# Gated cross attention with a mixture of experts: tiles of 128 tokens, an unrolled reordered program, and one product in plain fp32

## The chip, the core and the metric

The kernel runs on one core of a Trainium2 chip. The core has five engines that each run their own instructions in program order and wait for each other by semaphores: PE (matmuls), DVE (vector), ACT (scalar functions), POOL (general vector) and SP (here only the issue of DMAs). The metric is the time of one execution on the device in microseconds (us); lower is better.

## The reference

There are 32 batches of 112 tokens of width 256 (x) and a context of 375 rows of width 256 for each. All is fp32. With e the layer norm of x, the first half computes an attention and a product of features:

```python
Sim = (e @ w1)[:, :, None] + (ctx @ w2)[:, None, :] + einsum('bid,bjd->bij', e * w3, ctx) + b_sim
A = softmax(Sim, axis=2);  hq = A @ ctx
Batt = softmax(max(Sim, axis=2), axis=1);  hc = einsum('bi,bid->bd', Batt, e)
x = x + tanh(g_xattn) * (concat([e, hq, e * hq, e * hc]) @ W_qv + b_qv)
```

The second half is a mixture of 8 experts, of which each token takes the two with the largest gate values. The product with every expert is computed and weighted (zero for six of them):

```python
h = layernorm(x);  gate = softmax(h @ Wg);  top_val, top_idx = top_k(gate, 2)
x = x + tanh(g_ffn) * sum(top_w * (h @ We)[top_idx])
```

## The kernel before

One batch of 112 tokens is one tile, and the work of three batches overlaps in one step: attention of batch s, features and layer norm of batch s-1, experts of batch s-2. `run_steps` emits the first steps unrolled, then a loop whose body is two steps, then the last steps unrolled. Every engine runs its part of a step in the order written out by hand; semaphores tie them.

Large products that need precision are split: an operand is rounded to fp32r (`_hi`), the rest is subtracted (`_lo`), and three fp32r passes replace one fp32 product (`split_product`, line 296). An expert unit is the product of a tile with two experts, 512 columns, two halves of the contraction, six passes; a tile has four units. The two products with rows of W_qv (for hq and f = e*hq) and the product of e with the combined weight wp = W_e + hc * W_ehc are split too and add up in one PSUM bank (bank_t): 18 passes. For the latter ACT copies wp into wp_hi (L468), DVE computes wp_lo and eT_hi (L645, L641) and POOL eT_lo (L661).

PE's order in a step is: scores (L332), the 18 passes, a unit, the transpose of the row maxima m (L355), the transposes of a_norm (L361), a unit, the transposes of h (L367), the gate logits (L375), attention times context (L386), the broadcast of the batch attention (L391), the transposes of the next e (L397), two units. DVE's order is: the maximum over the scores (L522), statistics of the next x, a_norm (L539), x2 (L544, the row of x after the first half) and its statistics, the maximum over m (L559), expert unit 0, h (L567), e (L572), the eight small operations of the gate (L596 to L621), hc (L627), wp (L633), f and its split. ACT takes exponentials, copies out of PSUM and expert units 1 to 3; POOL takes the low parts, the inverse square root (L679) and the sum of the expert parts. SP loads x, the context in two layouts (cT and c_in), and stores the result, all on one queue.

Of the kernel before, what the change touches and what calls it, by code (L numbers as in the profile page):

```python
# [17 lines left out]
def gated_cross_attention_moe(nc, x, ctx_kv, ctx_kv_t, g_xattn, g_ffn, w_sim, b_sim, w_qv, b_qv, w_gate, w_exp, out):  # L18
# [9 lines left out]
    assert L <= P and SP * CT == S and SP <= P and UNITS == 4 and NF == 4 * KD and B % 2 == 0  # L28

    ctx = ExitStack()  # L30
    with ctx:
# [6 lines left out]

# [4 lines left out]
        gates = sb("gates", [L, 2])  # L43
        tg = sb("tg", [L, 2])
# [48 lines left out]
        wp_hi = sb("wp_hi", [P, KD, D], F32R)  # L93
        wp_lo = sb("wp_lo", [P, KD, D], F32R)
        x2 = [sb(f"x2_{p}", [L, D]) for p in range(2)]
        h = sb("h", [L, D])
        hT = sb("hT", [P, KD, L])
        hT_hi = [sb(f"hT_hi{p}", [P, KD, L], F32R) for p in range(2)]
        hT_lo = [sb(f"hT_lo{p}", [P, KD, L], F32R) for p in range(2)]
        lg = sb("lg", [L, E])  # L100
        top = sb("top", [L, 8])
        top_idx = sb("top_idx", [L, 8], U32)
        top_idxf = sb("top_idxf", [L, 2])
        ntop = sb("ntop", [L, 1])
        top_exp = sb("top_exp", [L, 8])
        lg_sum = sb("lg_sum", [L, 1])
        top_pair = sb("top_pair", [L, 1])
        gate_den = sb("gate_den", [L, 1])
        gate_rinv = sb("gate_rinv", [L, 1])
        gate_w = sb("gate_w", [L, 2])  # L110
        w_first = sb("w_first", [L, E])
        w_second = sb("w_second", [L, E])
        w8 = [sb(f"w8_{p}", [L, E]) for p in range(2)]
        o_dve = [sb(f"o_dve{p}", [L, D]) for p in range(2)]
        o_act = [sb(f"o_act{p}", [L, E - 2, D]) for p in range(2)]
        o_pair = sb("o_pair", [L, 2, D])

# [4 lines left out]
        bank_e = bank("bank_e")  # L122
        bank_s = bank("bank_s")
        bank_t = bank("bank_t")
        bank_h = bank("bank_h")
        bank_m = [bank("bank_m0"), bank("bank_m1")]

# [5 lines left out]
        s_x = [sem(f"s_x{p}") for p in range(2)]  # L133
        s_c = [sem(f"s_c{p}") for p in range(2)]
        s_out = [sem(f"s_out{p}") for p in range(2)]
        s_ident = sem("s_ident")
        s_iota = sem("s_iota")
# [4 lines left out]
        s_wexp_lo = [sem(f"s_wexp_lo{u}") for u in range(UNITS)]  # L142
        s_dve = sem("s_dve")
        s_stats = [sem(f"s_stats{n}") for n in range(2)]
        s_mv = [sem(f"s_mv{n}") for n in range(2)]
        s_veps = sem("s_veps")
        s_rstd = sem("s_rstd")
# [12 lines left out]
        s_mT_tr = sem("s_mT_tr")  # L160
        s_m_nmax = sem("s_m_nmax")
# [5 lines left out]
        s_batt_exp = sem("s_batt_exp")  # L167
        s_batt_rinv = sem("s_batt_rinv")
        s_hq_av = sem("s_hq_av")
        s_hqb_mm = sem("s_hqb_mm")  # L170
        s_hqb = sem("s_hqb")
        s_hc = sem("s_hc")
        s_hq_hi = sem("s_hq_hi")
# [5 lines left out]
        s_wp_hi = sem("s_wp_hi")  # L179
        s_wp_lo = sem("s_wp_lo")  # L180
        s_qv = sem("s_qv")
        s_x2 = sem("s_x2")
        s_h = sem("s_h")
# [4 lines left out]
        s_lg_mm = sem("s_lg_mm")  # L188
        s_top = sem("s_top")
        s_top_idx = sem("s_top_idx")  # L190
        s_ntop = sem("s_ntop")
# [3 lines left out]
        s_unit = [sem(f"s_unit{u}") for u in range(UNITS)]  # L195
# [5 lines left out]
        GATE_LINKS = 6  # L201
        LOOP = (2, B // 2 - 1)

        def exists(i, p, d):

            return not isinstance(i, int) or 0 <= 2 * i + p + d < B

        def is_step(i, p, s):

            return isinstance(i, int) and 2 * i + p == s  # L210

        def upto(i, p, d):

            return i * 2 + (p + d + 1)

        def slot_upto(i, p, d):

            return i + ((p + d) // 2 + 1)

        def wait(eng, s, n):  # L220

            if not isinstance(n, int) or n > 0:
                eng.wait_ge(s, n)

        def run_steps(eng, step):

            for i in range(-1, LOOP[0]):
                for p in range(2):
                    step(i, p)
            with eng.Fori(*LOOP) as i:  # L230
                step(i, 0)
                step(i, 1)
            for i in range(LOOP[1], LOOP[1] + 3):
                for p in range(2):
                    step(i, p)

        block = ctx.enter_context(nc.Block())
# [3 lines left out]


        @block.sync
        def _(sp):
            def load_x(b, p):
                sp.dma_start(x_in[p][:, :], x[b, :, :]).then_inc(s_x[p], 16)

            def load_c(b, p):

                sp.dma_start(c_in[p][:, :, :], ctx_kv[b, :, :].rearrange("(q t) d -> q t d", t=CT)).then_inc(s_c[p], 16)  # L250

            def load_cT(b, p):
                sp.dma_start(cT[p][:, :, :], ctx_kv_t[b, :, :].rearrange("(k q) j -> q k j", q=P)).then_inc(s_cT[p], 16)

            with nc.allow_non_contiguous_dma("small weights as columns"):
                load_x(0, 0)
                load_cT(0, 0)
                load_c(0, 0)
                sp.dma_start(wsim_cols[:, :], w_sim.rearrange("(j q) -> q j", q=P)).then_inc(s_wsim, 16)
                load_x(1, 1)  # L260
                sp.dma_start(gates[:, 0:1], g_xattn.partition_broadcast(L)).then_inc(s_small, 16)
                sp.dma_start(gates[:, 1:2], g_ffn.partition_broadcast(L)).then_inc(s_small, 16)
# [3 lines left out]
                sp.dma_start(wg[:, :, :], w_gate.rearrange("(k q) e -> q k e", q=P)).then_inc(s_small, 16)  # L266
            sp.dma_start(wqv[:, :, :], w_qv.rearrange("(k q) n -> q k n", q=P)).then_inc(s_wqv, 16)
            load_cT(1, 1)
            load_c(1, 1)
# [3 lines left out]
            def step(i, p):  # L273
                if exists(i, p, 0) and exists(i, p, 2):
                    sp.wait_ge(s_e, upto(i, p, 0))
                    sp.wait_ge(s_xb, upto(i, p, 0))
                    load_x(i * 2 + (p + 2), p)
                    sp.wait_ge(s_sim, upto(i, p, 0))
                    load_cT(i * 2 + (p + 2), p)
                    wait(sp, s_hq_av, upto(i, p, 0))  # L280
                    load_c(i * 2 + (p + 2), p)
                if exists(i, p, -3):
                    sp.wait_ge(s_o, upto(i, p, -3))
                    sp.dma_start(out[i * 2 + (p - 3), :, :], o_dve[1 - p][:, :]).then_inc(s_out[1 - p], 16)

            run_steps(sp, step)
            for p in range(2):
                sp.wait_ge(s_out[p], 16 * (B // 2))


        @block.tensor
        def _(pe):
            def split_product(dst, lhs, rhs, first, last):

# [4 lines left out]
            def experts(i, p, u):  # L299

                if not exists(i, p, -2):
                    return
                earlier = upto(i, p, -3)
                if u == 0:
# [433 lines left out]
```

## Time and profile before

| what | value |
|---|---|
| time, median of 3 runs | 457.24 us (456.86 to 457.52) |
| time of the profiled execution | 457.02 us |
| its span, first to last instruction | 455.2 us |
| busy: PE / DVE / ACT / POOL | 413.2 / 380.5 / 213.0 / 296.8 us |
| one steady step | 12.95 us |
| DMA | 35.44 MB, mean 78 GB/s |

A busy share is the time in which an engine has an instruction in flight; matmuls overlap each other, so a row's length can be longer than the distance to the next. The chain of waits is the better guide to what a piece costs: it gives each piece only the time that it adds. The granted clock (PEclk) is 1.00 in the windows from 45 us on until the end of the work and lower before.

### The profile page before, as it was taken

To read this page: it belongs to the slowest core of one execution; us is meant where nothing else is said; L and a number is where in the kernel's file an instruction comes from. 1 tells how busy PE (TensorE), PEld (TensorE's weight loads), DVE (VectorE), ACT (ScalarE), POOL (GpSimd) and SP (SyncE) were. 2 spreads that over 40 slices of the span, in tenths; PEclk is the share of its full clock that TensorE was granted. 3 is DMA by queue.
4 is the path that set the end of the run, shared out by engine and by line. 5 is a ranking of instruction groups with operands and counts; after the bars stand their busy time and mean duration, and the time that the engine had idled before them with its cause. 6 is when DMAs were issued, how large, how long until landed. Compare 5 with 4: busy or idle time off the path is not lost.

```text
span 455.2 us, 8982 instructions
## 1 busy us (share of the span) xinstructions
PE 413.2 (91%) x2304; PEld 318.4 (70%) x2304; DVE 380.5 (84%) x1417; ACT 213.0 (47%) x614; POOL 296.8 (65%) x372
## 2 busy tenths in 40 slices
PE   2658999999999999999999999999999999999984
PEld 1446677777777777787777777877777777777762
DVE  1769888988899889988898889888898898888761
ACT  2333444545555445455554444555544454555332
POOL 1346477766666777666667776666667767666666
PEclk9985999999999999999999999999999999999999
DMA  5942112322212222222122222222222222210000
GB/s 148 295 132 63 50 59 76 89 88 88 77 64 72 66 72 87 88 88 87 56 76 62 72 86 88 88 88 58 79 62 74 78 88 88 88 44 12 10 10 22
DMA packets 25883, 35.44 MB, mean 78 GB/s; under 512 B 3216, under 2 KB 21872, under 8 KB 25872
## 3 DMA queue, kind: packets, MB, share of 16 engines
q1 hardware_dynamic: 25872, 35.31, 26.1%
q8 instruction: 5, 0.08, 0.1%
q14 instruction: 6, 0.05, 0.0%
HBM read 31.63 MB, written 3.67 MB: 78 GB/s over the span
## 4 chain that ended last, share of the span: by engine, by line
PE 75%; DVE 7%; POOL 5%; ACT 4%; DMA 3%; issue 3%; SPq 2%; POOLq 0%; DVEq 0%
PE bank_m L296 33%; PE bank_t L296 12%; PE bank_h L386 8%; PE bank_s L332 7%; PE bank_s L375 5%; DMA wexp<-in_L_ffn_We 3%; PE bank_e L367 3%; ACT hT L441 2%; PE bank_h L391 2%; PE bank_e L397 2%; PE bank_t L361 2%; POOL o_pair L671 1%; DVE h L567 1%; DVE wp L633 1%; POOL rstd L679 1%
## 5 line engine op out<-in xcount | busy, mean ns | idle before, releaser
L296 PE MATMUL bank_m<-wexp_hi,hT_hi 128*112 128x512 f32 x256 | 105.4, 412 | 0.0
L296 PE MATMUL bank_m<-wexp_hi,hT_lo 128*112 128x512 f32 x256 | 101.0, 395 | 0.0
L296 PE MATMUL bank_m<-wexp_lo,hT_hi 128*112 128x512 f32 x256 | 100.6, 393 | 0.0
L416 ACT ACTIVATE o_act<-bank_m,w 112x256 f32<-112x256 f32 x192 | 80.5, 472 | 15.8 <-PE bank_m L296 15.8
L661 POOL TENSOR_TENSOR hq_lo<-hqb,hq_hi 128x224 fp32r<-128x224 f32 x32 | 27.0, 845 | 73.2 <-DVE hq_hi L630 73.2
L661 POOL TENSOR_TENSOR f_lo<-f,f_hi 128x224 fp32r<-128x224 f32 x32 | 39.3, 1227 | 31.2 <-DVE f_hi L638 31.2
L296 PEld LDWEIGHTS bank_m<-wexp_lo,hT_hi 128*112 128x112 f32 x256 | 44.8, 175 | 14.9
L332 PE MATMUL bank_s<-cT,qT 128*112 128x375 f32 x128 | 49.8, 514 | 5.2 <-ACT qT L458 5.2
L296 PEld LDWEIGHTS bank_m<-wexp_hi,hT_hi 128*112 128x112 f32 x256 | 44.9, 175 | 9.8 <-issue 0.2
L296 PEld LDWEIGHTS bank_m<-wexp_hi,hT_lo 128*112 128x112 f32 x256 | 44.8, 175 | 9.3
L386 PE MATMUL bank_h<-aT,c_in 125*128 125x112 f32 x384 | 50.7, 284 | 0.5 <-ACT aT L438 0.5
L435 ACT ACTIVATE batt<-bank_h,m_nmax 1x112 f32<-1x112 f32 x32 | 11.1, 346 | 82.4 <-DVE m_nmax L559 82.4
L386 PEld LDWEIGHTS bank_h<-aT,c_in 125*128 125x128 f32 x384 | 47.9, 201 | 0.8 <-ACT aT L438 0.8
L671 POOL TENSOR_TENSOR o_pair<-o_act 112x512 f32<-112x512 f32 x32 | 41.2, 1287 | 3.0 <-ACT o_act L416 3.0
L633 DVE SCALAR_TENSOR_TENSOR wp<-wqv,hc 128x256 f32<-128x256 f32 x64 | 41.4, 688 | 0.0
L332 PEld LDWEIGHTS bank_s<-cT,qT 128*112 128x112 f32 x128 | 23.6, 187 | 19.5 <-ACT qT L458 6.2
L661 POOL TENSOR_TENSOR hT_lo<-hT,hT_hi 128x224 fp32r<-128x224 f32 x32 | 24.4, 764 | 19.0 <-DVE hT_hi L582 19.0
L375 PE MATMUL bank_s<-wg,hT 128*112 128x112 f32 x128 | 21.1, 288 | 13.9 <-ACT hT L441 13.9
L567 DVE TENSOR_SCALAR h<-x,mv,rstd 112x256 f32<-112x256 f32 x32 | 27.4, 855 | 5.4 <-POOL rstd L679 4.5
L429 ACT ACTIVATE a_exp<-bank_s,nmax 112x375 f32<-112x375 f32 x32 | 18.4, 574 | 27.5 <-DVE nmax L522 27.5
L679 POOL TENSOR_TENSOR rstd<-veps,neghalf 112x2 f32<-112x2 f32 x34 | 23.8, 700 | 10.8 <-DVE veps L556 10.8
L441 ACT COPY hT<-bank_e 128x224 f32<-128x224 f32 x32 | 11.0, 345 | 41.7 <-PE bank_e L367 41.7
(100 smaller groups left out, 1034.2 us busy)
## 6 DMA issues: line engine op xcount, KB each, us to landing
cT<-in_ctx_t SPq DMA_DIRECT2D x32, 375.0 KB, 3.1
c_in<-in_ctx SPq DMA_DIRECT2D x32, 375.0 KB
x_in<-in_x SPq DMA_DIRECT2D x32, 112.0 KB, 4.8
out_x<-o_dve SPq DMA_DIRECT2D x32, 112.0 KB, 5.2
wexp<-in_L_ffn_We SPq DMA_DIRECT2D x2, 1024.0 KB, 14.4
wqv<-in_L_xattn_W_qv SPq DMA_DIRECT2D x1, 1024.0 KB, 8.3
w_rows<-in_L_xattn_w_sim SPq DMA_DIRECT2D x1, 112.0 KB, 4.8
bqv_rows<-in_L_xattn_b_qv SPq DMA_DIRECT2D x1, 112.0 KB, 5.0
```

The lines of the kernel that those rows point to most:

```text
L296: mm = pe.matmul(dst, lhs[a], rhs[b], start=first and n == 0, stop=last and n == 2)
L332: mm = pe.matmul(bank_s[0:L, 0:S], qT[:, k, :], cT[p][:, k, :], start=k == 0, stop=k == KD - 1)
L375: mm = pe.matmul(bank_s[0:L, 0:14 * E], hT[:, k, :], wg[:, k, :].unsqueeze(1).to_broadcast([P, 14, E]), start=k == 0, stop=k == KD - 1)
L386: mm = pe.matmul(bank_h[:, k * L:(k + 1) * L], c_in[p][:, t, k * P:(k + 1) * P], aT[:, t, :], start=t == 0, stop=t == CT - 1)
L416: ins = act.activation(o_act[p][:, 2 * (u - 1) + j, :], bank_m[u % 2][0:L, j * D:(j + 1) * D], ACT.Copy, scale=w8[p][:, 2 * u + j:2 * u + ...
L429: act.activation(a_exp[:, :], bank_s[0:L, 0:S], ACT.Exp, bias=nmax[:, 0:1], accum_out=a_sum[:, 0:1]).then_inc(s_exp, 1)
L441: act.copy(hT[:, :, :], bank_e[:, 0:KD * L].rearrange("q (k l) -> q k l", k=KD)).then_inc(s_hT, 1)
L567: dve.tensor_scalar(h[:, :], x2[q][:, :], mv[:, 1, 0:1], rstd[:, 1:2], ALU.subtract, ALU.mult).then_inc(s_h, 1)
L633: ins = dve.scalar_tensor_tensor(out=wp[:, k, :], in0=wqv[:, 3 * KD + k, :], scalar=hc[:, k:k + 1], in1=wqv[:, k, :], op0=ALU.mult, op1=AL ...
L661: pool.tensor_tensor(dst, src, high.bitcast(F32), ALU.subtract).then_inc(done, 1)
L671: pool.tensor_tensor(o_pair[:, :, :], pair[:, :, 0, :], pair[:, :, 1, :], ALU.add).then_inc(s_o_pair, 1)
L679: pool.tensor_tensor(rstd[:, :], veps[:, :], neghalf[:, :], ALU.pow).then_inc(s_rstd, 1)
```

## The change

The program has no loop any more: it is written out for steps -2 to 34. The second half works on 28 tiles of 128 tokens instead of 32 of 112. The rows of x2 of one batch go from `x2` into tiles `xt` by DMAs inside SBUF (`repack`, 56 in all), and the layer norm, the gate, the experts and the output work on these tiles. A tile's front (h, its transposes, the gate logits, the two largest) stands two steps after its last batch; the gate's arithmetic is done for two tiles at once (`GROUPS`, with single tiles at both ends), and a tile's units come at the earliest one step after its group: `units_of` deals out four units to even and three to odd steps, fewer where none are ready, eight to step 32, in four places (`slot`). Units begin in step 4; steps 6 and 11 hold one and two, steps 31 to 34 hold 3, 8, 6 and 4. Unit 0 of a tile (all units of the last tile) is taken out of PSUM by DVE, which adds it into `xt`; the others by ACT as before.

The product of e and wp is two plain fp32 matmuls, so wp_hi, wp_lo, eT_hi and eT_lo are gone. hc is no longer a sum on DVE over a broadcast row: PE turns the batch attention into a column and multiplies e by it. a_norm and e are computed on ACT, and hq_hi too. The statistics of x are taken for two batches at once in even steps. DVE alone computes the low parts of the expert weights, ACT the high ones, at the end of steps 1, 2 and 3. The gate logits have 8 moving columns instead of 112.

```diff
+    GROUPS = [1, 1] + [2] * 12 + [1, 1]
...
+    front = {last_batch(t) + 2: t for t in range(NT)}
...
+    for n in range(UNITS * NT):
+        t, u = divmod(n, UNITS)
+        gated = last_batch(group_start[group_of[t]] + GROUPS[group_of[t]] - 1) + 2
+        step = max(step, gated + 1)
+        while len(units_of[step]) >= (4 - step % 2 if step < B else 8 if step < LAST else UNITS * NT):
+            step += 1
+        units_of[step].append((t, u))
...
+    def by_dve(t, u):
+        return u == 0 or t == NT - 1
...
+            def repack(b):
+                sp.wait_ge(s_x2, b + 1)
+                for t, at, first, n in pieces(b):
+                    if t >= TR:
+                        sp.wait_ge(s_out[t % TR], 16 * (t // TR))
+                    sp.dma_start(xt[t % TR][at:at + n, :], x2[b % XR][first:first + n, :]).then_inc(s_xt[t % TR], 16)
...
-                    parts = [((hq_hi, hq_lo), (wqv_hi, wqv_lo), 0, (s_hq_hi, s_hq_lo)),
-                             ((f_hi, f_lo), (wqv_hi, wqv_lo), KD, (s_f_hi, s_f_lo)),
-                             ((eT_hi[q], eT_lo[q]), (wp_hi, wp_lo), 0, (s_eT_hi, s_eT_lo, s_wp_hi, s_wp_lo))]
...
+                slot(s, 0)
+                if has(s):
+                    pe.wait_ge(s_a, s + 1)
+                    wait(pe, s_aT, s)
+                    wait(pe, s_hT, sum(1 for f_ in front if f_ < s))
+                    for i in range(CT):
+                        mm = pe.transpose(bank_t[0:SP, i * L:(i + 1) * L], a_norm[:, i * SP:(i + 1) * SP], ident[0:L, 0:L])
...
+                    pe.wait_ge(s_wp, b + 1)
+                    for k in range(KD):
+                        mm = pe.matmul(bank_q[0:L, 0:D], eT[b % 2][:, k, :], wp[:, k, :], start=False, stop=k == KD - 1)
...
+                    pe.wait_ge(s_batt_rinv, s + 1)
+                    pe.matmul(bank_r[0:L, M_COL:M_COL + 1], batt[0:1, :], batt_rinv[0:1, s:s + 1],
+                              start=True, stop=True).then_inc(s_col_mm, 1)
...
+                    pe.wait_ge(s_col, s + 1)
+                    for k in range(KD):
+                        mm = pe.matmul(bank_r[:, HC_COL + k:HC_COL + k + 1], e[s % 3][:, k * P:(k + 1) * P],
+                                       batt_col[:, s:s + 1], start=True, stop=True)
...
+                    act.wait_ge(s_rinv, s + 1)
+                    wait(act, s_aT_tr, s)
+                    act.activation(a_norm[:, :], a_exp[:, :], ACT.Copy, scale=a_rinv[:, s:s + 1]).then_inc(s_a, 1)
...
+                    act.activation(e[b % 3][:, :], x_in[b % 4][:, :], ACT.Identity, scale=rstd1[:, b:b + 1],
+                                   bias=shift1[:, b:b + 1]).then_inc(s_e, 1)
...
-                    act.copy(wp_hi[:, :, :], wp[:, :, :]).then_inc(s_wp_hi, 1)
...
+                    dve.tensor_copy(hc[:, s, :], bank_r[:, HC_COL:HC_COL + KD]).then_inc(s_hc, 1)
...
+                    dve.max(top[:, t, :], bank_s[:, 0:E]).then_inc(s_top, 1)
+                    dve.wait_ge(s_top, t + 1)
+                    dve.max_index(top_idx[:, t, :], top[:, t, :], bank_s[:, 0:E]).then_inc(s_idx, 1)
+                if s in group_end_steps:
+                    if t == 0:
+                        dve.wait_ge(s_iota, 1)
+                    dve.wait_ge(s_idx, t + 1)
+                    gate_top(group_end_steps[s])
+                if s + 1 in front and s < B:
+                    stats_tile(front[s + 1])
+                slot(s, 2)
+                if s in group_end_steps:
+                    gate_weights(group_end_steps[s])
+                slot(s, 3)
...
-                    dve.tensor_scalar(a_norm[:, :], a_exp[:, :], a_rinv[:, 0:1], None, ALU.mult).then_inc(s_a, 1)
```

On PE, this is the part of a steady step of before between its second and its third expert unit (bank_e, bank_s, bank_h are PSUM banks, wg the gate weights):

```order
L367 MATMUL bank_e<-ident,h 128x112 x2
L375 MATMUL bank_s<-wg,hT 112x112 x2
L386 MATMUL bank_h<-aT,c_in 128x112 x6
L391 MATMUL bank_h<-batt,batt_rinv 128x112
L397 MATMUL bank_e<-ident,e 128x112 x2
```

And this is the part of a step of the changed program (step 14) between its first and its second unit; bank_q holds the sum of the feature products, bank_r the columns:

```order
L412 MATMUL bank_t<-ident,a_norm 125x112 x3
L416 MATMUL bank_r<-ident,m 1x112
L422 MATMUL bank_q<-wp,eT 112x256 x2
L430 MATMUL bank_h<-aT,c_in 128x112 x6
L434 MATMUL bank_r<-batt_rinv,batt 112x1
L441 MATMUL bank_t<-ident,h 128x128 x2
L449 MATMUL bank_e<-ident,e 128x112 x2
```

The transposes of a_norm and m, the product with wp and attention times context now follow each other, with the batch column (L434) behind them and ahead of the transposes of h and e; the logits moved behind the second unit.

On DVE, these are the last operations of a steady step of before, up to the next maximum over the scores:

```order
L630 CAST hq_hi<-hqb 128x224
L633 SCALAR_TENSOR_TENSOR wp<-wqv,hc 128x256 x2
L636 TENSOR_TENSOR f<-eT,hqb 128x224
L638 CAST f_hi<-f 128x224
L641 CAST eT_hi<-eT 128x224
L645 TENSOR_TENSOR wp_lo<-wp,wp_hi 128x512
L522 TENSOR_REDUCE nmax<-bank_s 112x1
```

These are the last ones of a step of the changed program in which a gate group ends (xt is a tile, hot the one-hot of the two chosen experts, w their weights):

```order
L597 TENSOR_TENSOR hot<-iota,top_idxf 128x32
L585 BN_STATS stats<-xt 128x6
L587 BN_AGGR mv<-stats 128x2
L589 TENSOR_SCALAR veps<-mv 128x1
L605 TENSOR_REDUCE lg_sum<-top_exp 128x2
L606 TENSOR_TENSOR top_pair<-top_exp 128x2
L608 SCALAR_TENSOR_TENSOR gate_den<-lg_sum,top_pair 128x2
L611 RECIPROCAL gate_rinv<-gate_den 128x2
L613 SCALAR_TENSOR_TENSOR gate_w<-top_exp,tg,gate_rinv 128x4
L617 TENSOR_TENSOR hot_w<-hot,gate_w 128x32
L621 TENSOR_TENSOR w<-hot_w 128x16
L627 TENSOR_REDUCE nmax<-bank_s 112x1
```

The next maximum over the scores now stands behind the statistics of a tile and, where a group ends, behind the seven operations of the gate; ahead of these rows stand the copy of hc, wp, the two largest logits and their index.

## Rows read from the trace of the kernel before

**Rows 1.** Page, part 1: busy us (share of the span) and instructions.

```profile
PE 413.2 (91%) x2304; PEld 318.4 (70%) x2304; DVE 380.5 (84%) x1417; ACT 213.0 (47%) x614; POOL 296.8 (65%) x372
```

**Rows 2.** Chain of waits, one steady step: start us, us, what.

```profile
300.01 2.79 PE bank_m L296 x12
302.81 1.26 PE bank_s L332 x4
304.07 2.11 PE bank_t L296 x18
306.18 1.40 PE bank_m L296 x6
307.58 0.10 PE bank_h L355
307.68 0.33 PE bank_t L361 x3
...
309.40 0.42 PE bank_e L367 x2
...
309.84 0.35 ACT hT L441
...
310.24 0.65 PE bank_s L375 x4
310.88 1.34 PE bank_h L386 x12
312.22 0.40 PE bank_h L391 x2
312.62 0.34 PE bank_e L397 x2
```

**Rows 3.** Timeline of DVE, same step: start us, us, engine, line, operation, idle before.

```profile
301.08 1.29 DVE L633 SCALAR_TENSOR_TENSOR wp<-wqv,hc 128x256 f32<-128x256 f32 x2
...
304.11 0.55 DVE L522 TENSOR_REDUCE nmax<-bank_s 112x1 f32<-112x375 f32 x1 [0.34 <-PE bank_s L332]
...
305.65 0.72 DVE L539 TENSOR_SCALAR a_norm<-a_exp,a_rinv 112x375 f32<-112x375 f32 x1
...
311.00 0.17 DVE L597 MAX8 top<-bank_s 112x8 f32<-112x8 f32 x1
...
311.34 0.16 DVE L600 FIND_INDEX8 top_idx<-top,lg 112x8 uint32<-112x8 f32 x1
311.82 0.23 DVE L602 TENSOR_TENSOR top_pair<-top_exp 112x1 f32<-112x1 f32 x1 [0.32 <-ACT top_exp L446]
...
313.37 0.17 DVE L621 TENSOR_TENSOR w<-w_first,w_second 112x8 f32<-112x8 f32 x1
```

**Rows 4.** Groups of instructions by form: busy us, mean ns, idle before.

```profile
L567 DVE TENSOR_SCALAR h<-x,mv,rstd 112x256 f32<-112x256 f32 x32 | 27.4, 855 | 5.4 <-POOL rstd L679 4.5
...
L429 ACT ACTIVATE a_exp<-bank_s,nmax 112x375 f32<-112x375 f32 x32 | 18.4, 574 | 27.5 <-DVE nmax L522 27.5
...
L572 DVE TENSOR_SCALAR e<-x_in,mv,rstd 112x256 f32<-112x256 f32 x32 | 17.8, 558 | 1.6 <-POOL rstd L679 1.6
...
L544 DVE SCALAR_TENSOR_TENSOR x<-bank_t,tg,xb 112x256 f32<-112x256 f32 x32 | 15.1, 472 | 2.3 <-PE bank_t L296 2.3
...
L547 DVE BATCH_NORM_STATS2 stats<-x 112x6 f32<-112x256 f32 x32 | 13.7, 427 | 1.1
```

**Rows 5.** Timeline of PE, scores of steps 1 and 3.

```profile
21.26 2.84 PE L332 MATMUL bank_s<-cT,qT 128*112 128x375 f32 x4 [1.12 <-ACT qT L458]
...
56.31 1.43 PE L332 MATMUL bank_s<-cT,qT 128*112 128x375 f32 x4
```

**Rows 6.** Chain of waits, head.

```profile
11.05 15.56 DMA wexp<-in_L_ffn_We
```

**Rows 7.** Page, part 6: issues, KB each, us to landing.

```profile
out_x<-o_dve SPq DMA_DIRECT2D x32, 112.0 KB, 5.2
```

**Rows 8.** Windows: PE, PEld, DVE, ACT, POOL busy, granted clock, DMA share, GB/s.

```profile
30.00:45.00 15.00, 9.90 (x38) 7.32 (x37) 13.37 (x37) 5.31 (x15) 9.50 (x9) 0.54 0.16 47
```

More of the change, by code:

```diff
@@ L194, in gated_cross_attention_moe @@
         s_w8 = sem("s_w8")
-        s_unit = [sem(f"s_unit{u}") for u in range(UNITS)]
+        s_unit = sem("s_unit")
         s_o_dve = sem("s_o_dve")
@@ L199, in gated_cross_attention_moe @@
         s_o = sem("s_o")
[L201 to L218, printed above, removed]
+        GATE = 8
         def wait(eng, s, n):
-            if not isinstance(n, int) or n > 0:
+            if n > 0:
@@ L223, in wait, with has @@
                 eng.wait_ge(s, n)
[L225 to L237, printed above, removed]
+        def has(b):
+            return 0 <= b < B
         def unit_weights(u):
@@ new lines, in _ @@
+            pe.wait_ge(s_ident, 1)
+            for s in STEPS:
+                t = front.get(s, -1)
+                if has(s):
+                    pe.wait_ge(s_qT, s + 1)
+                    pe.wait_ge(s_cT[s % 2], 16 * (s // 2 + 1))
+                    wait(pe, s_exp, s)
+                    wait(pe, s_idx, sum(1 for f_ in front if f_ < s))
+                    for k in range(KD):
+                        mm = pe.matmul(bank_s[0:L, 0:S], qT[:, k, :], cT[s % 2][:, k, :], start=k == 0, stop=k == KD - 1)
@@ new lines, in slot @@
+            def slot(s, place):
+                for t, u in units(s, place):
+                    if by_dve(t, u):
+                        continue
+                    n = UNITS * t + u
+                    act.wait_ge(s_unit, n + 1)
+                    if u == 1:
+                        act.wait_ge(s_w8, group_of[t] + 1)
+                        wait(act, s_o, t - 1)
+                    for j in range(2):
+                        ins = act.activation(o_act[t % 2][:, 2 * (u - 1) + j, :], bank_m[n % 2][:, j * D:(j + 1) * D], ACT.Copy,
+                                             scale=w8[:, t, 2 * u + j:2 * u + j + 1])
+                    ins.then_inc(s_unit_act, 1)
@@ L485, in _, with slot @@
         def _(dve):
-            dve.memset(mv[:, :, :], 1.0).then_inc(s_dve, 1)
-            dve.wait_ge(s_dve, 1)
-            def weights(i, p):
-                if is_step(i, p, -1):
+            def slot(s, place):
+                for t, u in units(s, place):
+                    if not by_dve(t, u):
+                        continue
+                    n = UNITS * t + u
+                    dve.wait_ge(s_unit, n + 1)
+                    dve.wait_ge(s_w8, group_of[t] + 1)
+                    for j in range(2):
+                        if u or j:
+                            dve.wait_ge(s_o_dve, dve_adds(t, u) - 2 + j)
+                        dve.scalar_tensor_tensor(out=xt[t % TR][:, :], in0=bank_m[n % 2][:, j * D:(j + 1) * D],
+                                                 scalar=w8[:, t, 2 * u + j:2 * u + j + 1], in1=xt[t % TR][:, :],
+                                                 op0=ALU.mult, op1=ALU.add).then_inc(s_o_dve, 1)
@@ L710, in _, with slot @@
-            run_steps(pool, step)
+            def slot(s, place):
+                for t, u in units(s, place):
+                    link = 4 * t
+                    if u == 3 and t < NT - 1:
+                        pool.wait_ge(s_unit_act, 3 * t + 2)
+                        wait(pool, s_o, t)
+                        pair = o_act[t % 2][:, 0:4, :].rearrange("l (u j) d -> l u j d", j=2)
+                        pool.tensor_tensor(o_pair[:, :, :], pair[:, :, 0, :], pair[:, :, 1, :], ALU.add).then_inc(s_o_pair, 1)
+                        pool.wait_ge(s_o_pair, link + 1)
+                        pool.tensor_tensor(o_pair[:, 0, :], o_pair[:, 0, :], o_pair[:, 1, :], ALU.add).then_inc(s_o_pair, 1)
+                    if u == 0 and t > 0:
+                        finish(t - 1)
```

881 lines of the change are left out of this document (457 added, 424 removed).

## The prediction

> **What bounds the kernel now.** I read the busy shares first, then the chain of waits over one steady step, then DVE in order of time, and last the head. PE is busy 91% of the span and DVE 84% [rows 1]. The reader is to see in the chain that the path stays on PE: a step repeats every 12.95 us (from 300.01 to the end of the last row, 312.62+0.34), and all of it is PE's work in PE's order but for 0.35 us in which PE waits for ACT's copy of hT [rows 2]. So in the steady part a step costs the sum of its PE pieces. DVE runs close behind: its maximum over the scores starts as the scores end (304.07 and 304.11) [rows 2, 3]. Steady steps run from the scores of step 3 (56.31) [rows 5] to step 31; 28 periods of 12.95 later that is 418.9, and 36.3 of the 455.2 us follow. So: head 56.3, 28 steps, tail 36.3.
>
> **The change on PE, per step.** Passes of unchanged size keep their rates: scores 1.26, the two split products with W_qv 12 of the 18 passes of 2.11, so 1.41, transposes of a_norm 0.33, of m 0.10, attention times context 1.34, transposes of e 0.34 [rows 2].
> The product of e and the combined weight goes from 6 split passes (0.70) to 2 plain fp32 matmuls. The scores are two plain fp32 matmuls of 375 columns in 1.26 [rows 2], so 256 columns cost 0.86: 0.16 dearer on PE. Its splitting (wp_hi on ACT, wp_lo and eT_hi on DVE, eT_lo on POOL) goes; all of it stood beside PE, so this pays PE nothing and frees DVE.
> New small matmuls: the batt column replaces a 0.40 broadcast [rows 2]; it has one moving column for 112, so 0.22 (two passes at 1.34/12 each) to 0.40, and I take 0.30. The product for hc has four passes, at least 0.45 at that pace and at most the 0.65 of the four gate passes [rows 2]; I take 0.47. The batt column also waits: x2 (0.47) [rows 4] now stands on DVE ahead of the maximum over m, and maximum, exponential and reciprocal follow. On 375 columns these three take 1.54 (304.11 to 305.65) [rows 3], on 112 about 1.0 by estimate, so the column is ready 1.6 after the product ends, and the 1.34 product hides all but 0.2 with issue. A step without tiles: 1.26+1.41+0.86+0.33+0.10+1.34+0.34+0.30+0.47+0.20 = 6.6.
> A tile adds transposes of h (0.35, as those of e) and gate logits with 8 columns for 112 (0.45 to 0.65, I take 0.50): 0.85. The copy of hT now has a unit of experts beside it, so that wait goes.
> Expert units stay at six passes of 512 columns, 1.40 each [rows 2]; 128 tokens ride on the same columns. There are 28x4 = 112 for 32x4 = 128, a saving of 22.4.
> Units start in step 4 for step 2 and run 4 in even and 3 in odd steps, so 91 lie in steps 4 to 30 and 21 after them; of the tiles' fronts 24 lie there. PE alone: 27x6.6 + 24x0.85 + 91x1.40 = 326, or 12.07 a step.
>
> **What is late next.** DVE stands in program order, so I follow one round from one maximum over the scores to the next. The maximum to the start of a_norm takes 1.54 [rows 3]; a_norm itself moves to ACT, where I price it as the exponential on the same tile, 0.57 [rows 4]: 2.15 with a handover. Then PE: 0.33+0.10+0.86+1.34+0.50+0.35+0.34, a unit 1.40, hc 0.47: 5.7. Then DVE's tail before the next maximum: copying hc 0.25, wp 1.25 [rows 3], maximum and index 0.5 (311.00 to 311.50) [rows 3], statistics of the next tile 0.85 (0.43 plus two small ones and waits) [rows 4], together 2.85; where a gate group ends also 0.5 for its one-hot part and 1.6 for seven dependent small operations, bounded by the eight of before, 1.72 from 311.82 to 313.54 [rows 3]: 5.0. One tile eviction (two of 0.47 [rows 4]) adds 0.95 where it falls in the last two slots.
> The round is 10.7 without and 12.85 with a gate group. PE's odd step is 6.6+0.85+4.2 = 11.65, the even one 13.05. So odd steps that end a group (13, 15, 17, 27, 29) wait 1.2 each, step 24 with a late eviction 0.8, the thin steps 6 and 11 (one and two units) 2.7 each. I add 4 for places where the scores wait for the index that shares their bank, where the pair of statistics of x delays x2, and where POOL, held by an expert sum in its third slot, is late with f_lo: 16.2 in all.
> SP gains 56 copies of x2 into tiles inside SBUF. They are issued behind the context load of the step and ahead of the output store; from x2 to DVE's statistics there are about 6 us, so I cost them at nothing as long as one lands within that. The trace of before has no such copy; its nearest row, the 112 KB store, lands in 5.2 at the median [rows 7].
> The Trainium skill's page "DMA: Bandwidth & Descriptors" (Latency and other measured facts) speaks against moving data this way, with some 2 us of fixed cost for a DMA. By that figure, an estimate, the copy stays inside the 6 us, and by the row as well.
>
> **Head.** The weights of the experts land at 26.6 (11.05+15.56) [rows 6], and steps 0 to 3 carry no units. The first scores of step 1 stay near 22 (21.26) [rows 5], their maximum at 24.8. A round without a unit is 2.15+4.3 = 6.4, plus hc and wp 1.5. Step 1 adds one split of expert weights on ACT and DVE (2.2): next maximum at 35. Step 2 adds statistics and a split (2.05): 45. Step 3 adds the first tile, its gate and two splits: 0.35+0.5+0.5+0.85+1.6+2.4: 59. The scores of step 4 therefore stand where an undisturbed step would have started at 57 (59 less 1.26 and the 0.65 by which two split products and a unit outlast 2.15). PE's clock may be at its lower level in part, as from 30 to 45 before (mean 0.54) [rows 8]; DVE decides there, so I add nothing.
>
> **Tail.** Step 31: 6.6-0.34+0.85+4.2+1.2 = 12.5. Step 32: 1.41+0.86+0.85 and 8 units = 14.3. Step 33: 0.85 and 6 units = 9.25. Step 34: 4 units 5.6, last eviction 0.95, store about 3. Sum 45.6, 9 more than before: the backlog of the late start.
>
> **Sum.** 57+326+16.2+45.6 = 444.8 of span. The profiled execution took 457.02 for a span of 455.2, so 1.8 more: 446.6, I say 447. It stands 0.2 under the median of 457.24. Against before, the head has one step more behind it at 57 (gain 12), the steady part gives 4 or 5, the tail takes 9.
>
> **Rivals.**
> A, the tail on DVE is hidden: its small operations overlap, PE is never late, and the small matmuls come at their lower ends (0.15 a step less). Then 447-16-4 = 427. For it: DVE loses a_norm, e and the splits. Against it: the waits between the gate operations.
> B, slower: DVE's tail is stretched by POOL. The same shape takes 0.855 as h and 0.558 as e [rows 4], so an operation beside POOL can take half as long again. The tail's 4.4 of arithmetic would then grow by 2.3 in 12 group steps: 447+28 = 475. It decides from 0.85 a group step on (10 us in 12), a fifth more than I priced. Against it: the rows I used already hold such neighbours. The Trainium skill's "GPSIMD Engine Reference" (Key points) has the two engines share SBUF interfaces when DVE reads two SBUF inputs, which the gate products do; the difference between h and e agrees with it.
> C, the copies into tiles land late: at 7.5 us DVE would stand 1.5 in each of 27 steps, 487; the 5.2 row speaks against it.
> D, the head at PE's lower clock costs 3 us in each of two steps: 453.
> That the change does not do what it says I see only in the unrolled program's longer code; the head and tail of before are already unrolled, and PE's chain shows no stop for it.
>
> **Chances.** Forecast 0.50 (own range 438 to 457), A 0.20, B 0.20, C 0.04, D 0.06. About 0.2% is what a measurement of this kernel can tell from no change, so faster means under 456.3: nearly all of the forecast, A and D, 0.72; same 0.05; slower 0.23. The range 426 to 466 leaves out the far half of B and C and the tip of A.
>
> **What would show it.** Right: expert units 672 passes at 0.23 apart; eT times wp near 0.86; steps without a gate group near 12; in odd group steps the transposes of a_norm wait for ACT's a_norm, and that for DVE's maximum, by 1 to 2 us; step 4 near 57; some 45 us behind the scores of step 31. Wrong: PE waits in every step, at the batt column or the scores (the round is longer than I have it); DVE's statistics waiting for a DMA (C); wp or the gate products well over 0.6 and 0.25 (B); a granted clock below 1 after step 5.

## The result and the profile after

454.58 us at the median against 457.19 for the kernel before: ratio 0.9947, 95% interval 0.9925 to 0.997. The forecast was 447.0, a gain of 2.2%; a quarter of it came. The page's part 1, to be set beside [rows 1], and the first line of its chain:

```profile
PE 403.9 (89%) x2248; PEld 329.4 (73%) x2248; DVE 296.4 (65%) x965; ACT 214.9 (47%) x628; POOL 235.9 (52%) x311
PE 52%; DVE 28%; ACT 8%; issue 7%; DMA 1%; POOL 1%; SPq 1%; DVEq 0%; ACTq 0%; POOLq 0%
```

The same line of the chain of the kernel before:

```profile
PE 75%; DVE 7%; POOL 5%; ACT 4%; DMA 3%; issue 3%; SPq 2%; POOLq 0%; DVEq 0%
```

DVE's busy share fell from 84% to 65%, and yet its share of the path that sets the end rose from 7% to 28%, while PE's fell from 75% to 52%. The chain of waits at the end of step 13 and in step 14 (start us, us, what):

```profile
185.42 0.17 DVE lg_sum L605
...
186.09 1.00 DVE gate_w L613
187.09 0.02 issue
187.11 0.20 DVE hot_w L617
187.31 0.02 issue
187.34 0.60 DVE w L621
187.93 0.47 DVE nmax L627
...
189.32 0.62 ACT a_norm L493
189.94 0.04 issue
189.98 0.58 PE bank_t L412 x3
```

The scores of step 14 start at 184.07 and run 1.49, but their maximum starts only at 187.9: the gate's seven operations stand ahead of it, and PE waits 1.61 us for a_norm. POOL's timeline in the same stretch (start us, us, engine, line, operation, out and in with shapes):

```profile
185.77 1.29 POOL L739 TENSOR_TENSOR o_pair<-o_act 128x512 f32<-128x512 f32 x1
187.14 0.77 POOL L741 TENSOR_TENSOR o_pair<-o_pair 128x256 f32<-128x256 f32 x1
```

Put the two together: gate_w ends at 187.09, POOL's addition at 187.06; w ends at 187.94, POOL's next one at 187.91. gate_w and w are over 128x4 and 128x16 elements. PE's waits over the whole run (us in total, times, longest):

```profile
PE bank_t L412 <- ACT a_norm L493: 17.4, 12, 2.9
PE bank_s L389 <- DVE top_idx L694: 12.8, 11, 2.5
```

### The profile page after: what moved, and what is told of

It is laid out like the page before. It is cut to its first block, busy times and chain, and to the rows that moved or that the text cites. A ratio compares the mean times of both kernels' runs of the same rounds, so it can differ in the third digit from the quotient of the medians.

```text
span 452.5 us, 7657 instructions
## 1 busy us (share of the span) xinstructions
PE 403.9 (89%) x2248; PEld 329.4 (73%) x2248; DVE 296.4 (65%) x965; ACT 214.9 (47%) x628; POOL 235.9 (52%) x311
## 4 chain that ended last, share of the span: by engine, by line
PE 52%; DVE 28%; ACT 8%; issue 7%; DMA 1%; POOL 1%; SPq 1%; DVEq 0%; ACTq 0%; POOLq 0%
PE bank_m L355 22%; PE bank_q L355 7%; PE bank_q L422 6%; DVE wp L687 6%; PE bank_s L389 6%; DVE x L648 3%; PE bank_t L412 3%; DVE f L669 2%; ACT o_act L481 2%; ACT a_norm L493 2%; PE bank_r L434 2%; DVE gate_w L613 2%; ACT batt L500 2%; PE bank_r L455 2%; DVE nmax L627 1%
## 5 line engine op out<-in xcount | busy, mean ns | idle before, releaser
L481 ACT ACTIVATE o_act<-bank_m,w 128x256 f32<-128x256 f32 x162 | 67.4, 466 | 63.8 <-PE bank_m L355 63.6
L355 PE MATMUL bank_m<-wexp_hi,hT_hi 128*128 128x512 f32 x224 | 93.9, 419 | 2.1 <-DVE xt L564 2.1
L355 PE MATMUL bank_m<-wexp_hi,hT_lo 128*128 128x512 f32 x224 | 88.7, 396 | 0.0
L355 PE MATMUL bank_m<-wexp_lo,hT_hi 128*128 128x512 f32 x224 | 88.3, 394 | 0.0
L389 PE MATMUL bank_s<-cT,qT 128*112 128x375 f32 x128 | 52.3, 534 | 16.1 <-DVE top_idx L694 12.8
L739 POOL TENSOR_TENSOR o_pair<-o_act 128x512 f32<-128x512 f32 x27 | 34.7, 1285 | 40.2 <-ACT o_act L481 40.2
L355 PEld LDWEIGHTS bank_m<-wexp_lo,hT_hi 128*128 128x128 f32 x224 | 42.2, 189 | 10.2
L355 PEld LDWEIGHTS bank_m<-wexp_hi,hT_hi 128*128 128x128 f32 x224 | 42.5, 190 | 8.8 <-DVE xt L564 2.5
L687 DVE SCALAR_TENSOR_TENSOR wp<-wqv,hc 128x256 f32<-128x256 f32 x64 | 47.4, 781 | 1.1
L648 DVE SCALAR_TENSOR_TENSOR x<-bank_q,tg,xb 112x256 f32<-112x256 f32 x32 | 15.5, 484 | 48.2 <-PE bank_q L422 48.2
L355 PEld LDWEIGHTS bank_m<-wexp_hi,hT_lo 128*128 128x128 f32 x224 | 42.5, 190 | 6.1
L564 DVE SCALAR_TENSOR_TENSOR xt<-bank_m,w,xt 128x256 f32<-128x256 f32 x62 | 29.9, 482 | 6.0 <-PE bank_m L355 4.9
L422 PE MATMUL bank_q<-wp,eT 128*112 128x256 f32 x128 | 33.5, 384 | 0.0
```

What stands on the lines that cost most here:

```text
L355: mm = pe.matmul(dst, lhs[a], rhs[b], start=first and n == 0, stop=last and n == 2)
L389: mm = pe.matmul(bank_s[0:L, 0:S], qT[:, k, :], cT[s % 2][:, k, :], start=k == 0, stop=k == KD - 1)
L422: mm = pe.matmul(bank_q[0:L, 0:D], eT[b % 2][:, k, :], wp[:, k, :], start=False, stop=k == KD - 1)
L481: ins = act.activation(o_act[t % 2][:, 2 * (u - 1) + j, :], bank_m[n % 2][:, j * D:(j + 1) * D], ACT.Copy, scale=w8[:, t, 2 * u + j:2 * u ...
L564: dve.scalar_tensor_tensor(out=xt[t % TR][:, :], in0=bank_m[n % 2][:, j * D:(j + 1) * D], scalar=w8[:, t, 2 * u + j:2 * u + j + 1], in1=xt ...
L648: dve.scalar_tensor_tensor(out=x2[b % XR][:, :], in0=bank_q[0:L, 0:D], scalar=tg[0:L, 0:1], in1=xb[b % 2][:, :], op0=ALU.mult, op1=ALU.add ...
```

## The experiments

Four theories. **Theory 1**: DVE's tail (wp, index, gate) ahead of the next maximum sets the excess, and POOL lengthens it. **Theory 2**: PE's own pieces do. **Theory 3**: the thin steps 6 and 11 and a lower clock behind them. **Rival 2**, formed later: POOL's own results come late. The kernel after stands at 454.6.

The last column has the waits of the whole run (17.4 and 12.8 in the kernel after, of which 7.9 and 2.1 lie ahead of step 5).

| run | us | ratio to before (95%) | PE waits at a_norm, index (us) |
|---|---|---|---|
| e1_gate_later | 450.3 | 0.986 (0.984 to 0.988) | 7.5, 14.3 |
| e2_logits_bank | 458.3 | 1.002 (0.999 to 1.005) | 31.6, 0 |
| e3_no_sum | 439.0 | 0.959 (0.956 to 0.962) | 12.8, 6.8 |
| e4_split_wp | 489.1 | 1.072 (1.067 to 1.076) | 31.4, 20.4 |
| e5_wp_later | 444.1 | 0.972 (0.970 to 0.975) | 19.3, 2.3 |
| e6_ones | 463.1 | 1.014 (1.012 to 1.016) | 28.6, 10.0 |
| e7_wp_gate | 434.1 | 0.952 (0.948 to 0.956) | 7.0, 5.3 |
| e8_wp_gate_ones | 436.2 | 0.954 (0.952 to 0.956) | 7.7, 6.0 |
| e9_pool_memset | 439.4 | 0.962 (0.959 to 0.964) | 10.4, 8.0 |
| e10_wp_gate_no_sum | 422.6 | 0.927 (0.924 to 0.930) | 6.3, 2.0 |
| e11_gate_tail | 432.3 | 0.948 (0.945 to 0.950) | 7.2, 5.2 |
| e12_stats | 447.7 | 0.981 (0.974 to 0.987) | 7.9, 10.3 |

**e1, the gate behind the next maximum** (not shown: the seven operations, which stand behind h in odd steps and behind the batt column's reciprocal in even ones, and ACT's exponential for them)

```diff
-                if s in group_end_steps:
...
-                    gate_top(group_end_steps[s])
...
+                ended = group_end_steps.get(s - 1, -1)
+                if ended >= 0:
...
+                    gate_top(ended)
                 if has(s):
                     dve.wait_ge(s_exp, s + 1)
```

> The changed kernel, but the gate's work of a finished group (the one-hot part and the seven dependent operations) stands on DVE behind the next step's maximum over the scores, not ahead of it. Theory 1 (DVE's tail sets the excess): in steps 13, 17, 27, 29 the maximum no longer waits for the gate, the transposes of a_norm lose their wait of 1 to 2 us there, PE's excess of 34 us in steps 5 to 30 falls to 15 to 25, and the time is 437 to 446. Theory 2 (PE's own pieces and hand-overs set it): within 1.5 us of 454.6. Theory 3 (the thin steps and the lower clock in steps 7 and 12): the gate moves nothing in these steps, within 2 us of 454.6.

450.3: the direction is theory 1's, the size is not. The waits at a_norm fall by 10 us, and from step 5 on none is left; those at the index stay: that index stands behind wp, which had not moved. The gate now also delays the reciprocal of the row sums, by up to 0.6 us, and the end behind the scores of step 31 grows from 46.2 to 48.7.

**e2, the logits in another bank**

```diff
-                        mm = pe.matmul(bank_s[:, 0:E], hT[t % 2][:, k, :], wg[:, k, :], start=k == 0, stop=k == KD - 1)
+                        mm = pe.matmul(bank_h[:, LG_COL:LG_COL + E], hT[t % 2][:, k, :], wg[:, k, :], start=k == 0, stop=k == KD - 1)
```

> The changed kernel, but the gate logits go to columns 256 to 263 of the bank of hq, so that the scores no longer wait for DVE's index of the maximum. Theory 1: the 12.8 us of PE waits at the index go, but the maximum over the scores still stands behind wp, maximum, index and gate on DVE, so most of the wait comes back at the transposes of a_norm: 450 to 454. Theory 2 (the wait at the shared bank is itself the loss): 12.8 us less, 440 to 443. Theory 3: as theory 1.

That reading of theory 2 falls: the index wait goes and all of it comes back at a_norm. Theory 1's 450 to 454 is missed too. That the run is 3.7 us slower still goes with its clock (mean 0.963 for 0.981): steps 4, 7 and 12 are 14.8 us longer together, steps 13 to 30 are 1.9 shorter. Windows of step 7 (PE, PEld, DVE, ACT, POOL busy, granted clock, DMA share, GB/s):

```profile
94.00:98.00 4.00, 3.98 (x22) 3.16 (x22) 3.72 (x16) 0.68 (x2) 2.02 (x4) 1.00 0.51 163
98.00:102.00 4.00, 0.94 (x5) 0.59 (x4) 2.43 (x7) 1.27 (x3) 2.65 (x4) 0.81 0.09 26
102.00:106.00 4.00, 4.00 (x17) 3.49 (x17) 1.19 (x4) 0.88 (x3) 0.00 (x0) 0.50 0.00 0
106.00:110.00 4.00, 4.00 (x15) 3.40 (x15) 1.81 (x7) 2.15 (x7) 2.05 (x3) 0.50 0.41 119
```

PE waits 3.06 us for a_norm up to 101.4 and then runs at 0.50, the lower of its two levels, for over 8 us. In steps 5 to 30 PE's waits of over 0.15 us come to 20.4 us, as in the kernel after (20.3), but 17.1 us of these steps for 10.2 lie at the lower level: here fewer and longer waits went with more time at it.

**e3, POOL without the experts' sum**

```diff
-                        pool.tensor_tensor(o_pair[:, :, :], pair[:, :, 0, :], pair[:, :, 1, :], ALU.add).then_inc(s_o_pair, 1)
...
-                pool.tensor_tensor(xt[t % TR][:, :], xt[t % TR][:, :], o_pair[:, 0, :], ALU.add).then_inc(s_o, 1)
+                pool.tensor_tensor(xt[t % TR][:, 0:8], xt[t % TR][:, 0:8], o_act[t % 2][:, 5, 0:8], ALU.add).then_inc(s_o, 1)
```

> The changed kernel, but POOL leaves out the sum of the experts' parts (five additions of 256 to 512 columns a tile; only an 8-column addition stays that holds the order), so the output lacks these parts. Theory 1, with POOL as what stretches DVE: gate_w falls from 0.69 to about 0.25 us, w from 0.42 to about 0.25, f from 0.81 to about 0.40; the excess loses 8 to 15 us, 439 to 447. Rival: the gate operations are long of themselves (broadcast operands), gate_w stays over 0.55, within 2 us of 454.6. Theory 3: within 2 us.

15.5 us faster than the kernel after. DVE's groups by form, first the kernel after, then this run (busy us, mean ns, idle before):

```profile
L687 DVE SCALAR_TENSOR_TENSOR wp<-wqv,hc 128x256 f32<-128x256 f32 x64 | 47.4, 781 | 1.1
L669 DVE TENSOR_TENSOR f<-eT,hq 128x224 f32<-128x224 f32 x32 | 25.8, 805 | 11.9 <-ACT hq L507 11.7
L613 DVE SCALAR_TENSOR_TENSOR gate_w<-top_exp,tg,gate_rinv 128x4 f32<-128x4 f32 x12 | 8.2, 686 | 0.4
L621 DVE TENSOR_TENSOR w<-hot_w 128x16 f32<-128x16 f32 x12 | 5.0, 420 | 0.4
```

```profile
L687 DVE SCALAR_TENSOR_TENSOR wp<-wqv,hc 128x256 f32<-128x256 f32 x64 | 35.9, 601 | 1.1
L669 DVE TENSOR_TENSOR f<-eT,hq 128x224 f32<-128x224 f32 x32 | 16.7, 521 | 12.1 <-ACT hq L507 12.1
L613 DVE SCALAR_TENSOR_TENSOR gate_w<-top_exp,tg,gate_rinv 128x4 f32<-128x4 f32 x12 | 3.5, 292 | 0.4
L621 DVE TENSOR_TENSOR w<-hot_w 128x16 f32<-128x16 f32 x12 | 2.6, 213 | 0.4
```

Nothing in DVE's program differs; the same operations are shorter, so the rival that gate_w is long of itself falls. This run alone doesn't separate theory 1 from rival 2.

**e4, the product split again**

```diff
-                        mm = pe.matmul(bank_q[0:L, 0:D], eT[b % 2][:, k, :], wp[:, k, :], start=False, stop=k == KD - 1)
+                        mm = split_product(bank_q[0:L, 0:D], (eT_hi[b % 2][:, k, :], eT_lo[b % 2][:, k, :]),
+                                           (wp_hi[:, k, :], wp_lo[:, k, :]), False, k == KD - 1)
```

> The changed kernel, but the product of e and the combined weight is split again: six float32r passes for two plain fp32 matmuls on PE, and wp_hi on ACT, wp_lo and eT_hi on DVE, eT_lo on POOL. Theory 1: 0.16 us a step less on PE saves little, and DVE's tail grows by wp_lo and eT_hi (0.5 to 1 us a step), POOL's by 0.4: 460 to 480. Theory 2 (PE is what counts): 28 x 0.16 = 4.5 us faster, 450. Theory 3: between, near 455.

34.5 us slower, beyond even theory 1's range. DVE's round now holds eT_hi (0.62 us in the mean) and, inside the tail, wp_lo (0.83), which waits for ACT's wp_hi in six steps (4.3 us together); the mean clock is 0.951. How the 34.5 divide among these is not shown. In this program the plain fp32 product, 0.16 us dearer on PE by forecast, pays; what it would be worth in the kernel before no run shows.

**e5, wp behind the next maximum**

```diff
 # DVE, step s, behind the maximum, m and the reciprocal
+                if has(s - 1):
+                    b = s - 1
...
+                        ins = dve.scalar_tensor_tensor(out=wp[:, k, :], in0=wqv[:, 3 * KD + k, :], scalar=hc[:, b, k:k + 1],
+                                                       in1=wqv[:, k, :], op0=ALU.mult, op1=ALU.add)
```

> The changed kernel, but the two operations for the combined weight wp stand on DVE behind the next step's maximum over the scores (and behind m and the reciprocal of the row sums), not ahead of it; their duration stays. Theory 1 (the length of DVE's tail ahead of the maximum sets the excess): 1.5 us a step off that tail, the waits of PE at a_norm and at the index (17.4 and 12.8 us) fall below 10 together, 430 to 440. Rival 2 (POOL's own lateness, not its neighbour's length, was what the run without the sum took away): POOL does as much as before, within 3 us of 454.6.

444.1, 10.4 us less with POOL's work as it was: rival 2 falls as the main cause, though theory 1's 430 to 440 is missed as well. The index wait nearly goes; that at a_norm stays, since the gate still stands ahead of the maximum.

**e6, every tile a gate group**: `GROUPS = [1] * NT`.

> The changed kernel, but every tile is a gate group of its own (28 groups for 16), so that steps 6 and 11 get their full number of expert units. Theory 3 (thin steps and the lower clock behind them): the four units that moved to the tail come back (5.6 us) and the lower clock of steps 7 and 12 goes (3 us), 444 to 449. Theory 1: 12 more gate tails of 2 us and more on DVE ahead of the maximum eat this, 455 to 470.

Theory 1's side: the twelve added gate tails cost more than the fuller steps give. Steps 7 and 12 do run at clock 1.00 here (0.81 and 0.88 in the kernel after). Theory 3 puts the lower clock down to the thin steps, but these alone don't bring it: e7, e10 and e11 below keep them and run steps 7 and 12 at 1.00, and e5 has 0.87 in step 7 and 1.00 in step 12. What does bring it no run separates.

**e7 and e8, wp and gate behind the maximum**, with the groups of the change and with 28: e5's move, and the gate beside the batt column's exponential.

```diff
+                if ended >= 0:
...
+                    gate_top(ended)
                 if has(s):
                     dve.wait_ge(s_batt, s + 1)
                     dve.reciprocal(batt_rinv[0:1, s:s + 1], batt_sum[0:1, s:s + 1]).then_inc(s_batt_rinv, 1)
+                if ended >= 0:
+                    gate_weights(ended)
```

> wp and the gate's work both behind the next maximum. Theory 1: DVE's tail is the copy of hc, the index and the statistics alone, so the steps are bound by PE but for the thin ones: excess under 10 us in steps 5 to 30, 424 to 434. Rival 2: 450 to 455.

> As the run with wp and gate moved, with 28 gate groups. Theory 1: with the gate off the path the 12 more groups cost nothing and the thin steps fill: 414 to 426. Theory 3 alone: 444 to 449. Rival: DVE's added gate work (28 times 2 us) makes x2 and the batt column late, 430 to 440.

e7 is 20.5 us faster than the kernel after, at the edge of theory 1's range, and more than e5 and e1 alone (10.4 and 4.2): either part left the other's tail in the way. Its gate stands later in the step than e1's, and 3.7 of the 20.5 lie in steps 7 and 12, at clock 1.00 now. From step 5 on no wait at a_norm is left, in e10 and e11 neither. e8 misses theory 1's range and lies in its rival's. Its four units leave the tail (43.2 for 49.2), but the thin steps of e7 were short, with little idle in them (step 6 goes from 9.56 to 13.94 us), so that saves nothing; and PE's waits at the batt column (3.9 for 2.7) and for h (1.9 in place of none) grow.

**e9, POOL fills instead of adding**

```diff
-                        pool.tensor_tensor(o_pair[:, 0, :], o_pair[:, 0, :], o_pair[:, 1, :], ALU.add).then_inc(s_o_pair, 1)
+                        pool.memset(o_pair[:, :, :], 0.0).then_inc(s_o_pair, 1)
```

> The changed kernel, but on POOL four fills with zero of 512 columns a tile take the place of the sum of the experts' parts (of which only an 8-column addition stays), so the output lacks these parts. Theory 1a (a DVE operation whose operands all lie in SBUF stands still until POOL's instruction that reads SBUF beside it ends): fills read nothing, so gate_w stays near 0.3 us, f near 0.5, and the time is that of the run without the sum, 437 to 442. Theory 1b (any POOL instruction holds DVE up): gate_w over 0.4, 442 to 452.

439.4, the time of the run without the sum, as 1a has it. The groups of gate_w and w, and one place in the timelines of POOL and DVE:

```profile
L613 DVE SCALAR_TENSOR_TENSOR gate_w<-top_exp,tg,gate_rinv 128x4 f32<-128x4 f32 x12 | 2.7, 223 | 0.4
L621 DVE TENSOR_TENSOR w<-hot_w 128x16 f32<-128x16 f32 x12 | 2.1, 175 | 0.4
```

```profile
184.00 0.53 POOL L740 MEMSET o_pair<- 128x512 f32 x1
184.22 0.17 DVE L621 TENSOR_TENSOR w<-hot_w 128x16 f32<-128x16 f32 x1
```

This w starts and ends inside a fill and takes 0.17, and all twelve gate_w of two tiles take 0.22.

**e10, both moves and no sum**: the edits of e7 and e3 together.

> wp and gate moved behind the next maximum, and POOL's sum left out too, so the output lacks these parts. Theory 1 (POOL's sum costs time only through DVE's tail): with the tail off the path the sum is worth 2 to 6 us, not the 15 that it was worth before: 428 to 432. Rival 2 (POOL's own lateness): the 15 us come on top, 417 to 421.

422.6, 11.4 under e7: theory 1 expected 2 to 6, rival 2 15; neither range has it. It isn't POOL's lateness: PE waits for POOL in neither run, and DVE 1.5 us in both. The tail is not the only place where POOL holds DVE: f takes 0.70 us in the mean in e7 and 0.52 here, wp 0.63 and 0.48. With the sum (e11, first: e7 with the last gate group earlier, below) and without it (second) PE's waits read:

```profile
PE bank_s L389 <- DVE top_idx L706: 5.2, 6, 1.1
PE bank_m L355 <- DVE xt L568: 3.3, 3, 2.1
PE bank_r L434 <- DVE batt_rinv L673: 2.7, 6, 0.9
```

```profile
PE bank_s L389 <- DVE top_idx L706: 2.0, 3, 0.7
PE bank_r L434 <- DVE batt_rinv L673: 1.2, 5, 0.4
PE bank_m L355 <- DVE xt L568: 0.5, 1, 0.5
```

7.5 of the 9.7 us between them stand in these rows, all waits for DVE.

**e11, the last gate group in its own step; e12, the pair of statistics behind the batt column's reciprocal**

```diff
# e11
-                ended = group_end_steps.get(s - 1, -1) if s <= B else -1
+                ended = group_end_steps.get(s - 1, -1) if s < B else -1
# e12, besides: ahead of x2
-                if s % 2 == 0 and has(s + 2):
-                    stats_pair(s + 2)
# and behind batt_rinv
+                if s % 2 == 0 and has(s + 2):
+                    stats_pair(s + 2)
```

> As the run with wp and gate moved, but the gate group that ends in step 31 is worked in step 31 itself. The tail behind the scores of step 31, 49.2 us there for 46.2 in the changed kernel, waits for these weights: it falls to 46 to 47 and the time to 430 to 432. If it waits for something else: 434.

> As the run before, and the pair of statistics of x stands behind the reciprocal for the batt column in place of ahead of x2. Theory (the even steps' wait at the batt column, 2.7 us in the run with wp and gate moved, comes from the pair ahead of x2): 428 to 430. If e of the step after next then comes late: 431 to 438.

e11, at 432.3, has the lowest median with the whole computation, 0.948 of the kernel before; its end is 46.3 for 49.2, as expected, but its interval overlaps e7's. e12 lies outside both its ranges, 15.4 us above e11: the wait at the batt column goes, but evictions and index come later (7.4 and 10.3 us, for 3.3 and 5.2). With the batt column's 2.7 gone that is 6.5 net; the rest stays open, and its runs lie far apart (444.5 to 450.2).

## Why the prediction missed its size, by its own steps

Set beside the kernel before, step 5 starts 13.1 us earlier, steps 5 to 30 take the same (337.0 and 336.9), and the end behind the scores of step 31 is 10.2 longer; 2.7 of span remain. Cut in this way, the forecast had 12.4 earlier, 7.7 less and 9.7 longer: the 7.7 in the steps did not come. (The prediction's sentence that the steady part gives "4 or 5" doesn't follow from its own terms, which leave 7.4; its sum does not use it.)

**PE alone held.** The forecast for a step with a tile and without its 0.20 of wait is 11.45 odd and 12.85 even. e10, where PE waits little, shows it in the scores of steps 17, 18, 20, 21 and 22 (timeline of PE):

```profile
205.59 0.48 PE L389 MATMUL bank_s<-cT,qT 128*112 128x375 f32 x1
216.96 0.48 PE L389 MATMUL bank_s<-cT,qT 128*112 128x375 f32 x1
240.43 0.48 PE L389 MATMUL bank_s<-cT,qT 128*112 128x375 f32 x1
253.19 0.48 PE L389 MATMUL bank_s<-cT,qT 128*112 128x375 f32 x1
264.56 0.48 PE L389 MATMUL bank_s<-cT,qT 128*112 128x375 f32 x1
```

The differences are the steps: 17 and 21 take 11.37 each, step 20 takes 12.76. The product of e and wp took 0.88 (0.86 forecast).

**Head and tail held.** Scores of steps 4 and 5 of the kernel after, and of step 31, from PE's timeline, beside [rows 5]:

```profile
53.87 0.94 PE L389 MATMUL bank_s<-cT,qT 128*112 128x375 f32 x1 [2.08 <-DVE top_idx L694]
69.34 0.79 PE L389 MATMUL bank_s<-cT,qT 128*112 128x375 f32 x2
406.34 0.79 PE L389 MATMUL bank_s<-cT,qT 128*112 128x375 f32 x2
```

DVE's maxima of steps 1 to 4 start at 23.5, 33.5, 44.9 and 58.4 for 24.8, 35, 45 and 59. Step 5 starts at 69.34 against 57+13.05 = 70.05, though step 4 itself starts 3.1 earlier and is 2.4 longer, at clock 0.90. From 406.34 to the span's end of 452.5 are 46.2 for 45.6; this is the sum alone, its four parts are not separated.

**What is late next: this step failed.** Steps 5 to 30 took 337.0 for 329.1 (326 and 16.2 less step 4's 13.05), 7.85 more; with -0.7 in the head and +0.6 in the tail that is the 7.7 by which the span missed 444.8. Two things went wrong: the waits were sized too small, and a lower clock behind step 5, which its list of signs has, was put at nothing in the sum.

In e10, which has PE's instructions in the same order, the same steps take 308.5, 28.5 less. Steps 7 and 12 hold 4.2 of this. Windows of these two steps in the kernel after (first two lines) and in e10, columns as in e2:

```profile
92.57:106.80 14.23, 14.01 (x68) 11.26 (x69) 9.44 (x34) 5.33 (x17) 5.89 (x8) 0.81 0.26 81
158.00:172.38 14.38, 14.30 (x74) 12.20 (x75) 11.09 (x42) 6.42 (x19) 6.90 (x10) 0.88 0.25 76
85.80:97.23 11.43, 11.35 (x69) 9.53 (x69) 7.92 (x34) 5.13 (x17) 3.48 (x7) 1.00 0.34 113
144.16:157.11 12.95, 12.77 (x75) 10.76 (x75) 9.71 (x42) 6.38 (x19) 4.68 (x8) 1.00 0.34 105
```

PE hardly waits inside them in either run; the clock is lower in the kernel after. The other 24.3 us, with the 2.1 that PE still waits in e10, make 26.4 of waiting for the 21.4 put down (16.2, and 0.2 at the batt column in 26 steps). That is an estimate by difference; the waits of over 0.15 us that the trace lists for these steps come to 20.3. So the waits were 5.0 short and the clock 4.2, while PE's own work came 1.3 under its forecast (306.4, which is 308.5 less 2.1, for 307.7, which is 326 less 13.05 and 5.2): together the 7.85, but for rounding.

The listed waits say where, with their forecasts behind them: behind the odd group steps 8.2 us for 6.0, behind step 24 1.7 for 0.8, at the ends of the thin steps 2.3 and 2.5 for 2.7 each, elsewhere 5.6 for 4, of which 2.4 behind the group steps 8 and 22, for which nothing was put down by name. The waits at a_norm fall into the step behind the group, not into the odd group step itself as the named sign has it.

DVE's round of 12.85 measured 14.0 from the maximum of step 13 (173.85) to that of step 14 (187.86). The gate's term was short by 0.9 of this: its seven operations, 1.6 by [rows 3], took 2.5 (185.42 to 187.94), and from 1.3 to 2.9 over the 16 groups. wp, 1.25, took 1.36 there and 1.48 in the mean (47.4 us in 32 steps).

**Rival B had the place, not the law.** Its sign came: wp 0.78 and gate_w 0.69 in the mean. It took the 0.855 of h and 0.558 of e [rows 4] as "half as long again", but both are held: in the kernel before, h takes 0.81 or 0.82 in 30 of 32 steps and e 0.57 or 0.58 in 26, while undisturbed either takes 0.41. An operation held up stops until POOL's instruction ends, and its length says nothing: gate_w is 0.22 alone and up to 1.33 held. POOL's sum is worth 15.5 us in this way (e3), not 28, and part of what POOL costs lay in the forecast already, since the rows came from a kernel with the same neighbour: wp, 0.48 in e10, is 0.48 and 0.89 there. h and e read one SBUF tensor each, so they are no case of the two inputs that B names, though both are held; gate_w and w, which read two, are.

The Trainium skill's "SBUF — State Buffer" (SBUF: two separate sides) calls the port pair that DVE and GpSimd share an exclusive lock, held for a whole instruction. The trace agrees: in all 8 cases where w was held it ended 0.02 to 0.04 us after POOL's instruction. The page excepts a DVE operation with two SBUF inputs beside a GpSimd one that reads no SBUF; e9 agrees with its 0.22 for gate_w and 0.17 for w.

**The other rivals.** A did not come by itself; e7 and e11, 434 and 432 for its 427, come near it once the tail is moved. C is refuted, the copies into tiles land in 2.2 us at most, by the medians of their sizes (page, part 6):

```profile
xt<-x SPq DMA_DIRECT2D x8, 112.0 KB, 2.2
```

D came in other steps than named: 0.81 in step 7 and 0.88 in step 12, the 4.2 us above.

## What to carry to other kernels

Look at the shortest and longest duration of a DVE group, not its mean: two levels meant here that a neighbour on POOL stops it, and its price was then the rest of POOL's instruction. Small dependent DVE operations ahead of the one that releases PE were a dear place for this; what isn't needed at once (here wp and the gate) goes behind that release, and both together, since moving one left the other (20.5 us for 10.4 and 4.2). Moving a wait to another semaphore (e2), or work from the tail into steps that were short and hardly idle (e8), gained nothing. And when steps grow behind a wait, look at the clock: 4.2 of the 28.5 us here were no waiting.

## What was not expected of the hardware

Held operations end at a fixed lag behind POOL's instruction: f 0.24 to 0.26 in 23 of 32, f_hi 0.12 to 0.15 in 20 of 32, w 0.02 to 0.04. Not every instruction of POOL holds: beside its rstd of one column (0.55 us) w took 0.17 and 0.18. Not held were operations that read PSUM (x2 0.48 both alone and beside POOL, nmax 0.545) and the statistics (0.41 to 0.43). The trace of the kernel before shows it already: h took 0.82 from 308.51, and POOL's addition ran from 308.45 to 309.19, 0.14 before h's end.
